# Attention probabilities transposed by a DMA from SBUF to SBUF in place of TensorE

## The edit

PE's transposes, their PSUM bank and the moves out of it go. ACT takes the 1024 off p16 in place, in step s for head s-2. SP then issues, for each head, one transposing DMA of p16 (128 x 1024 f16) into pT, which now has four buffers; before it SP waits for ACT's pass and for the values product that last read that pT buffer. PE's values product waits for the DMA, and so does POOL before it writes a p16 buffer again. vint goes from bf16 to f16. The stores of rows for the mixture of experts stand in SP's program between the transposes.

```diff
-        vint = sb("vint", [P, NB, D], BF16)
+        vint = sb("vint", [P, NB, D], F16)
...
-        pT = sb("pT", [P, 2, NB, P], BF16)
+        pT = view(scratch, 8192, [P, NP, NB, P], F16)
...
+        def turns(b, h):
+
+            return 16 * (H // NP * b + h // NP)
...
-            for t in range(NB):
+            def turn_probs(b, h, first):
+                sp.wait_ge(p_plain, H * b + h + 1)
+                if h >= NP or not first:
+                    sp.wait_ge(pv_done, H * b + h - NP + 1)
+                sp.dma_start(pT[:, h % NP, :, :], p16[:, h % NP, :], transpose=True).then_inc(p_turned[h % NP], 16)
+
+            def store_rows(t):
                 sp.wait_ge(xr_ready, t + 1)
                 sp.dma_start(xrows[t * P:(t + 1) * P, :], xr[:, :]).then_inc(xr_stored, 16)
+
+            for b in range(NB):
+                for h in range(H):
+                    turn_probs(b, h, b == 0)
+                if b >= 1:
+                    store_rows(b - 1)
+            store_rows(NB - 1)
...
             def round_probs(b, h):
                 pool.wait_ge(exp_ready, H * b + h + 1)
+                if h >= NP or not isinstance(b, int) or b > 0:
+                    pool.wait_ge(p_turned[h % NP], turns(b, h))
...
-            def turn_probs(b, h, first):
-                pe.wait_ge(p_rounded, H * b + h + 1)
-                if h >= 1:
-                    pe.wait_ge(*moved(b, h - 1))
-                elif not first:
-                    pe.wait_ge(*moved(b - 1, H - 1))
-                for c in range(NB):
-                    last = nc.tensor.transpose(pb16[:, c, :], p16[:, h % NP, c * P:(c + 1) * P], identh[:, :])
-                last.then_inc(p_turned, 1)
-
             def values_c(b, h, first):
-                pe.wait_ge(*moved(b, h))
+                pe.wait_ge(p_turned[h % NP], turns(b, h) + 16)
...
-                    if s >= 3:
-                        turn_probs(b, s - 3, first)
-                    elif not first:
-                        turn_probs(b - 1, H + s - 3, False)
                     if s >= 4:
                         values_c(b, s - 4, first)
...
-            def move_probs(b, h):
-                if h in BY_DVE:
-                    return
-                act.wait_ge(p_turned, H * b + h + 1)
-                fn(pT[:, h % 2, :, :].rearrange("p c t -> p (c t)"), pbank[:, :].bitcast(F16), ACT.Copy,
-                   bias=-OFF16).then_inc(pT_by_act, 1)
+            def drop_offset(b, h):
+                act.wait_ge(p_rounded, H * b + h + 1)
+                fn(p16[:, h % NP, :], p16[:, h % NP, :], ACT.Copy, bias=-OFF16).then_inc(p_plain, 1)
...
-                    if s >= 3:
-                        move_probs(b, s - 3)
+                    if s >= 2:
+                        drop_offset(b, s - 2)
                     elif not first:
-                        move_probs(b - 1, H + s - 3)
+                        drop_offset(b - 1, H + s - 2)
```

More of the change, by code:

```diff
@@ L369, in flamingo_gated_two_layers @@
         p_rounded = sem("p_rounded")
-        p_turned = sem("p_turned")
-        pT_by_act = sem("pT_by_act")
-        pT_by_dve = sem("pT_by_dve")
+        p_turned = [sem(f"p_turned{i}") for i in range(NP)]
+        p_plain = sem("p_plain")
         pv_done = sem("pv_done")
@@ L421, in flamingo_gated_two_layers @@
         act_waited = sem("act_waited")
-        BY_DVE = (6,)
         NU = 2 * NJ
@@ L441, in unit @@
             return (kind, k) if (kind == "ffn" and has_b or kind in ("smax", "sexp") and has_a) else (None, 0)
-        def moved(b, h):
-            if h in BY_DVE:
-                return pT_by_dve, len(BY_DVE) * b + sorted(BY_DVE).index(h) + 1
-            rest = [i for i in range(H) if i not in BY_DVE]
-            return pT_by_act, len(rest) * b + rest.index(h) + 1
+        def turns(b, h):
+            return 16 * (H // NP * b + h // NP)
         mb16 = mbank[:, :].bitcast(BF16).rearrange("p (c t) -> p c t", t=P)
@@ L455, in flamingo_gated_two_layers @@
         ahead_ffn = [tbank[1][:, :], tbank[0][:, :], obank[:, :]]
-        pbank, xbank = tbank
+        xbank = tbank[1]
         xb16 = obank[:, :].bitcast(F16).rearrange("p (a k t) -> p a k t", a=2, k=KC)
@@ L460, in flamingo_gated_two_layers @@
         NPIECE = 4
-        pb16 = pbank[:, :].bitcast(F16).rearrange("p (c t) -> p c t", t=P)
         sb16 = [t[:, :].bitcast(BF16).rearrange("p (n c t) -> p n c t", n=2, t=P) for t in slot]
@@ L832, in values_c @@
                 for c in range(NB):
-                    last = mm(obank[:, h * HD:(h + 1) * HD], pT[:, h % 2, c, :],
-                              vint[:, c, h * HD:(h + 1) * HD], start=(c == 0), stop=(c == NB - 1))
+                    dst = obank[:, h * HD:(h + 1) * HD]
+                    val = vint[:, c, h * HD:(h + 1) * HD]
+                    last = mm(dst, pT[:, h % NP, c, :], val, start=(c == 0), stop=(c == NB - 1))
                 last.then_inc(pv_done, 1)
@@ L1027, in _ @@
             L = NB - 1
[L1028 to L1031, removed]
+            for h in range(H - 4, H):
+                values_c(L, h, False)
             turn_out(L)
@@ L1306, in _ @@
             exp_c(NB - 1, H - 1)
-            for h in range(H - 3, H):
-                move_probs(NB - 1, h)
+            for h in range(H - 2, H):
+                drop_offset(NB - 1, h)
             high_out(NB - 1)
@@ L1522, in max_c @@
                                         axis=AX.X, negate=True).then_inc(negmax_ready, 1)
[L1524 to L1529, removed]
             def norm_out(n):
@@ L1573, in body @@
                     extra(b, *unit(EARLY, s, has_a, has_b))
[L1574 to L1577, removed]
                     if s == 4 and has_b:
```

## The computation

```python
attn = jnp.einsum('bhqd,bhkd->bhqk', q, k)
attn = jax.nn.softmax(attn.astype(jnp.float32), axis=-1)
attn = _fq_unsigned(attn, axis=-1)      # round(p / s) * s with s = max(p) / 255
out = jnp.einsum('bhqk,bhkd->bhqd', attn, v)
out = jnp.transpose(out, (0, 2, 1, 3)).reshape(B, N, C)
return out @ Wp + bp
```

## Baseline

| what | value |
|---|---|
| time, median of 3 runs (lowest to highest) | 876.06 us (875.38 to 877.24) |
| profiled execution: time / span | 874.57 us / 872.8 us |
| PE, PEld busy in the span | 614.7 us (70%), 443.1 us (51%) |
| DVE, ACT, POOL busy | 614.6 us (70%), 505.6 us (58%), 381.5 us (44%) |
| second attention | about 135 to 588 us |
| chain that ended last: PE, DVE, ACT, issue | 31%, 23%, 13%, 11% |

### Profiler output for the unedited kernel

One profiled execution on the slowest core, in us unless ns is written; L12 is line 12 of the kernel. 1 busy time (PEld: TensorE's weight loads), 2 busy tenths in 40 slices (PEclk: granted clock), 3 DMA queues, 4 the chain that ended last, 5 costly groups with the idle time before them and its releaser, 6 DMA issues.

```text
span 872.8 us, 16677 instructions
## 1 busy us (share of the span) xinstructions
PE 614.7 (70%) x6057; PEld 443.1 (51%) x6115; DVE 614.6 (70%) x1239; ACT 505.6 (58%) x838; POOL 381.5 (44%) x535
## 2 busy tenths in 40 slices
PE   0873775876876967868768776651398978888843
PEld 0443434544544545545455554441377866777743
DVE  4587557778778777877877677636687886777733
ACT  1324225777786785776777888970175655656610
POOL 4000326365364374473653445540335655655540
PEclk9995588999998998988989988965599998999985
DMA  7100001000000000000000000001366777777632
GB/s 231 56 1 0 1 2 61 1 2 1 2 7 0 0 6 0 3 3 0 6 2 1 8 1 8 1 7 46 111 215 179 208 212 204 205 187 189 159 40 96
DMA packets 41244, 53.68 MB, mean 62 GB/s; under 512 B 3914, under 2 KB 33057, under 8 KB 41185
## 3 DMA queue, kind: packets, MB, share of 16 engines
q1 hardware_dynamic: 32353, 40.84, 14.6%
q0 software_dynamic: 8832, 12.06, 7.2%
HBM read 43.46 MB, written 9.44 MB: 61 GB/s over the span
## 4 chain that ended last, share of the span: by engine, by line
PE 31%; DVE 23%; ACT 13%; issue 11%; POOL 9%; DMA 6%; DVEq 5%; SPq 1%; POOLq 1%; ACTq 0%
ACT ex_flat L1220 5%; PE slot L692 5%; POOL ysum L664 4%; ACT pT L1215 3%; PE tbank L825 3%; DMA fa_flat<-xrows,scratch 3%; DVE nmx L1521 3%; DVEq L1908 2%; PE mbank L786 2%; DVE msb L1454 2%; PE tbank L692 2%; PE tbank L744 2%; PE tbank L747 2%; PE tbank L778 2%; POOL qm_flat L572 2%
## 5 line engine op out<-in xcount | busy, mean ns | idle before, releaser
L1521 DVE TENSOR_REDUCE nmx<-slot 128x1 f32<-128x1024 f32 x128 | 156.2, 1220 | 46.6 <-PE slot L814 45.3
L1220 ACT ACTIVATE ex_flat<-slot,nb,qsc 128x1024 f32<-128x1024 f32 x128 | 154.7, 1209 | 17.2 <-POOL nb L599 16.3
L1215 ACT ACTIVATE pT<-tbank 128x1024 bf16<-128x1024 f16 x120 | 123.3, 1027 | 58.7 <-PE tbank L825 58.1
L580 POOL TENSOR_SCALAR p16f<-ex_flat 128x1024 f16<-128x1024 f32 x128 | 134.9, 1054 | 14.1 <-ACT ex_flat L1220 3.3
L664 POOL DMA_INDIRECT ysum<-stage,scratch x46 | 76.9, 1672 | 82.7 <-DVE stage L1915 67.3
L599 POOL TENSOR_TENSOR nb<-nmx,qsc 128x1 f32<-128x1 f32 x128 | 25.8, 202 | 173.7 <-DVE nmx L1521 142.0
L825 PE MATMUL tbank<-identh,p16f 128*128 128x128 f16 x1024 | 87.6, 235 | 13.7 <-ACT pT L1215 11.0
L825 PEld LDWEIGHTS tbank<-identh,p16f 128*128 128x128 f16 x1024 | 71.1, 106 | 35.6 <-issue 16.9
L814 PE MATMUL slot<-kT_flat,qT 128*128 128x512 bf16 x198 | 70.9, 418 | 23.1 <-ACT ex_flat L1220 16.0
L564 POOL TENSOR_TENSOR rstd<-ve,neg_half 128x1 f32<-128x1 f32 x32 | 17.6, 550 | 139.8 <-DVE ve L1420 119.3
L1322 ACT ACTIVATE stage<-obank 128x1024 f16<-128x1024 f16 x23 | 23.5, 1023 | 88.6 <-PE obank L1075 88.6
(11 more groups left out here) (353 smaller groups left out, 1593.2 us busy)
## 6 DMA issues: line engine op xcount, KB each, us to landing
scratch<-in_L_ffn_w_dram SPq DMA_DIRECT2D x46, 640.0 KB, 5.2
cs_flat<-in_ctx_dram SPq DMA_DIRECT2D x1, 1024.0 KB, 5.9
xs<-in_x_dram SPq DMA_DIRECT2D x1, 1024.0 KB, 8.4
ysum<-scratch SPq DMA_DIRECT2D x1, 1024.0 KB, 4.5
xrows<-xr SPq DMA_DIRECT2D x8, 128.0 KB, 1.7
cs_flat<-ysum SPq DMA_DIRECT2D x2, 512.0 KB, 4.3
out_dram<-qm_flat SPq DMA_DIRECT2D x8, 128.0 KB, 1.8
stage<-in_L_ffn_gate_w_dram SPq DMA_DIRECT2D x1, 768.0 KB, 8.4
```

Source lines behind the costliest of these rows:

```text
L580: nc.gpsimd.tensor_scalar(p16[:, h % NP, :], ex[:, h % NE, :], 255.0, OFF16, ALU.mult, ALU.add).then_inc(p_rounded, 1)
L1215: fn(pT[:, h % 2, :, :].rearrange("p c t -> p (c t)"), pbank[:, :].bitcast(F16), ACT.Copy, bias=-OFF16).then_inc(pT_by_act, 1)
L1220: fn(ex[:, s % NE, :], slot[s % 2][:, :], ACT.Exp, scale=qsc[:, s:s + 1], bias=nb[:, s:s + 1], accum_out=sm[:, s:s + 1]).then_inc(exp_read ...
L1521: nc.vector.tensor_reduce(nmx[:, s:s + 1], slot[s % 2][:, :], op=ALU.max, axis=AX.X, negate=True).then_inc(negmax_ready, 1)
```

## Measured

Run time went up by 2.6%.

The changed kernel takes 898.12 us (median of 4 runs, 895.82 to 904.93) against 876.65 us before: 1.0258 times as long, 95% interval 1.0198 to 1.0317. The profiled execution, 904.93 us, is the longest of the four, so the two traces differ by 30.3 us (spans of 903.1 and 872.8 us), not by the 21.5 us of the medians.

What follows compares the result with a forecast made beforehand. No engine was taken as full in the steady blocks, where engines wait for one another in program order; ACT bounds the last stretch. About 5 us a block over six blocks, some 30 us, gave 848 us, range 818 to 935.

Steps and rivals of the forecast that it cites:

- the side that got 0.37: Whole kernel: the outcome slower than before the change, given a chance of 0.37, against 0.58 for faster.
- the upper end of the range: Whole kernel: 935 us; transposes one after the other through one queue would end the kernel near 933 us.
- Half of PE's 10.7 us of transposes a block: Attention blocks of 61.3 us: half of PE's transposes lie on the path, about 5 us a block gained.
- The 9.1 us a block in which ACT waited for the transposes: One 61.3 us block: ACT's standing before its move, waiting for PE's transposes, goes with them.
- ACT's new wait, for POOL's rounding: ACT's pass: rounding of 1.05 us starts before the exponential ACT does first, so the wait should mostly vanish.
- A PE with more idle time may be granted less clock: Last stretch, 63 us: PE's clock, already 0.79, may fall; no size in us was given.
- the last stretch would gain nothing: Last stretch, 63 us: bound by ACT, busy 54.05 us, so the change gains nothing there.
- A transposing DMA of 256 KB was to hide: Each head of 3.8 us: values run two steps after ACT's pass; four buffers hide up to about 3.5 us.
- The strongest way to the other side: Attention stretch: one queue, transposes at 4 us or more, 512 us replacing 455; no chance of its own given.

## Looking back

### Why the prediction was wrong

The main cause of the longer time is TensorE's granted clock. With the transposes taken off it, PE was granted 0.76 of the full clock in the steady blocks (240 to 436 us) in place of 0.92; the remaining matmuls took longer, the scores 505 ns each in place of 402, and the five blocks between the attention's first and its last two, 303.9 us together before, took 327.4 us. It is shown by adding work: with the DMA left out the kernel took 897.48 us, and with the same kernel plus eight transposes per head that nobody reads it took 871.68 us, at a clock of 0.92; with four per head it took 880.23 us, at 0.83.

- **Forecast: 848 us, range 818 to 935, faster with 0.58. Measured: 898.12 us against 876.65 us.** The time lies in the range, on the side that got 0.37, but by luck: the upper end of the range stood for a slow queue of DMAs, not for the clock.
- **Half of PE's 10.7 us of transposes a block were put on the path, a gain of about 5 us a block.** This is the step that failed: the sum had the rest of PE's work unchanged. Per instruction other than a transpose, PE's busy time from 240 to 436 us was 89.9 ns before ((148.09 - 34.8) / (1673 - 413)) and 118.4 ns after (139.11 / 1175). Over some 390 such instructions a block that is 11 us more, which is what the transposes had taken; PE is busy for 46.4 us a block as before, now without any transposes.
- **The 9.1 us a block in which ACT waited for the transposes were to go.** They went, and ACT's new wait, for POOL's rounding, came to 0.3 us in the whole run, as forecast; but this hardly shortened the steady blocks. With the clock kept by the unused transposes and no DMA, ACT waited for no transpose and the five blocks took 302.2 us, 1.7 us less than before. ACT's 29.1 us of waiting for transposes and 8.9 us for the bias, in 196 us, had become 32.6 us for the bias of the next exponential. As far as this wait was counted as time on the path, it was slack, and most of it moved to the next instruction.
- **"A PE with more idle time may be granted less clock" was said of the last stretch alone.** There the clock did fall, from 0.80 to 0.57 in the last two blocks, but it cost little: with no DMA they took 76.5 us at 0.57 and, with the unused transposes, 75.2 us at 0.86. ACT, busy for some 69 us in either, is nearest to full there. The same fall in the steady blocks was put at nothing, though the first layer's matmuls stand between the heads there and DVE and ACT wait for PE: from 240 to 436 us DVE's wait for the scores rose from 11.8 to 25.9 us, and ACT's for one group of first-layer matmuls from 12.9 to 21.3 us. It is the term that turned the sign. That the last stretch would gain nothing was off as well, though little: with the clock kept and no DMA the last two blocks took some 4 us less than before, and most of the 0.6% by which that kernel beat the one before.
- **A transposing DMA of 256 KB was to hide if it took up to about 3.5 us.** It landed in 3.1 us and hid in the steady blocks: from 240 to 436 us PE's matmuls waited for it 0.3 us in all and its weight loads 1.9 us. In the last two blocks it did not: the matmuls waited 20.3 us for it, and the two blocks took 79.9 us with it and 76.5 us without, so that they ended no shorter than before (79.3 us). The strongest way to the other side, a queue of transposes at 4 us or more each, did not come about; the other side came by the clock.

The Trainium skill, page "TensorE: Matmul & The Clock Gate", "Part 4: PE-mode transpose", says that the full clock does not engage for transposes, since they do not count as busy in the same way. This case does not bear that out: the edit that raised the clock from 0.76 to 0.92 consisted of transposes alone.

Open: whether the transposing DMA itself would cost more than the plain copy at a clock of 0.92, which no run has; and what removing the transposes would be worth at an unchanged clock, since no run had the one without the other.

### What to carry to other kernels

Before work is taken off TensorE, look at its granted clock in that stretch and ask what else keeps it busy there: here 87.6 us of transposes were removed and PE's busy time over the whole span fell by only 11.8 us (614.7 to 602.9), because the rest ran slower. If the clock falls after such a change, put the work back as work that nobody waits for: a run of that kind beside one without it (871.68 and 897.48 us here) tells the clock from the waits that the change brought in. And before an idle time in front of an in-order engine's instruction is counted as a gain, ask what the engine will wait for next: here, in a kernel that kept the clock at 0.92, 29.1 us of waiting for transposes went and the wait for the bias rose from 8.9 to 32.6 us.

### What the runs showed of the hardware

The clock has two levels, 1.2 and 2.4 GHz (0.50 and 1.00 in the windows). Three windows of 2 us of the kernel before, around a fall:

```profile
370.00:372.00 2.00, 0.44 (x2) 0.12 (x2) 1.78 (x5) 1.78 (x3) 1.82 (x4) 1.00 0.19 66
372.00:374.00 2.00, 0.36 (x2) 0.20 (x2) 0.88 (x3) 0.93 (x2) 1.91 (x5) 0.96 0.00 0
374.00:376.00 2.00, 1.77 (x19) 1.43 (x19) 1.93 (x5) 1.69 (x4) 1.70 (x4) 0.50 0.00 0
```

PE was busy for 0.44 and 0.36 of 2 us, and its work after that ran at 0.50. Six windows of the kernel after:

```profile
338.00:340.00 2.00, 0.62 (x3) 0.23 (x3) 1.94 (x4) 1.62 (x3) 1.48 (x2) 0.50 0.68 129
...
356.00:358.00 2.00, 2.00 (x8) 0.98 (x8) 0.70 (x1) 1.67 (x3) 0.00 (x0) 0.50 0.69 131
358.00:360.00 2.00, 2.00 (x10) 0.89 (x8) 1.81 (x4) 0.12 (x2) 1.24 (x2) 0.50 0.00 0
...
364.00:366.00 2.00, 2.00 (x9) 1.24 (x9) 1.40 (x2) 1.37 (x3) 0.14 (x1) 0.50 0.36 67
366.00:368.00 2.00, 2.00 (x16) 0.73 (x13) 1.73 (x3) 0.14 (x1) 1.09 (x2) 0.58 0.00 0
368.00:370.00 2.00, 1.51 (x14) 0.74 (x11) 0.34 (x2) 1.42 (x3) 0.55 (x1) 1.00 0.00 0
```

There the clock stood at 0.50 from 338 to 366 us. It rose after PE had been busy throughout from 364 to 368 us; but PE had been busy throughout from 356 to 360 us too, and the clock had stayed at 0.50, so these rows do not show what makes it rise. The block with this stretch is the longest of the five, 68.1 us.

The transposing DMA goes out in some 1,056 packets for each 256 KB ((176,410 - 41,244) / 128), keeps SP for 1.23 us (a plain copy: 0.47 us) and lands in 3.1 us (plain: 2.3 us). The Trainium skill, page "Advanced Engine Details and Errata", "X-Bar Transpose (TRN2)", calls transposing DMAs as fast as regular ones; here they took a third longer. DVE and ACT did not slow beside this traffic: the maximum over 1024 columns took 1,221 ns after and 1,220 ns before, the exponential 1,206 and 1,209 ns.
